# Pass 0 of a hybrid attention, mixture-of-experts and recurrence kernel: order of the rotated tiles, the high parts and block 1's rows on ScalarE

## Chip, cores and metric

The kernel runs on one core of a Trainium2 chip. The metric is the device time of one execution in microseconds, median over runs. Before the change: 504.67 us, median of 3 runs (503.02 to 505.32).

## The reference, cut

The input x is 2 x 1024 rows of 128 columns. Four layers follow one another, each added to x: linear attention with 16 heads of 8, a mixture of 16 experts (top 4) with a shared part, a gated recurrence, and the mixture again. The two parts that pass 0 of the kernel works on are these:

```
x = x + attn(layernorm(x))          # q, k rotated, relu; vk = sum(v_pad * k); num = vk . q; out = num / den
x = x + ffn(layernorm(x))
x = x + recurrence(layernorm(x))
x = x + ffn(layernorm(x))

# attn: q = relu(rope(x Wq)), k = relu(rope(x Wk)), v = x Wv, then (vk . q) / den, times Wo
# ffn:  y = sum over chosen experts of w * (silu(x G_e) * (x U_e)) D_e, plus the shared expert
```

## The kernel before, in words

The 2048 rows are four blocks (0 to 3) of 512 rows, each four tiles of 128. The feed-forward weights, routed and shared together, are cut into 25 units of 128 hidden columns. A pass is one block through the 25 units of one feed-forward layer; there are eight passes. In every unit TensorE computes a gate product G and an up product U into PSUM (three 512-column matmuls each, since fp32 is split into a high and a low part), ScalarE takes silu of G, VectorE (GpSimd for the first four units of pass 0) multiplies it by U, VectorE multiplies the routed ones by the expert weights (`hid`, L954), ScalarE rounds the result to its high part (`hid_hi`, L593), GpSimd subtracts it to get the low part (`hid_lo`, L444), and TensorE adds the down product (three more 512-column matmuls). `hid_sb` has two buffers, `hid_hi` and `hid_lo` five.

Beside the units each engine runs side work, written as generators that yield the unit at which the next step is due. `beside(sides, u)` runs, side after side in the order of the list, every step due by u; so the order of instructions of an engine is fixed in the program, and each engine takes its own in that order. Between engines only semaphores order anything.

In pass 0 (`first_ffn`) the side work is what remains of attention for blocks 2 and 3, and routing of block 1:

- Attention of a block has for each of its tiles a qkv product on TensorE (L1065, units 6 to 9 for block 2, 12 to 15 for block 3), two rotation products on VectorE (L707, L710) in the same unit, two rotation sums on GpSimd (L403, L405) behind the low part of units 2 to 5 and 11 to 14, and on ScalarE the values (`take_values`, L491) in the unit of the qkv product and the rotated tile (`keep_rotated`, L496) half a unit later. Then TensorE turns the four tiles of queries (L1084, units 10 and 16), ScalarE copies them (L505), and TensorE makes the kv product (L1075). Rotation buffers are double, and the qkv products of a block share one PSUM bank, or two in block 2, so the next waits until the values have been taken.
- Routing of block 1 (`late=True`) has a reciprocal root on GpSimd (L396), a row shift on VectorE (`zr_shift`, L771), four row activations on ScalarE (`zr`, L536), a turn on TensorE in unit 9 (L1034), copies to `xh` (L546, unit 10) and `zrT` (L550), the low part `xl` on VectorE (L781), the logits (L1148, unit 12), silu of them (`silu_logit`, L553), and then the ranking steps on VectorE.
- Weight pieces are rounded and split on ScalarE (L510) and GpSimd (L411) in between.

`first_ffn` on ScalarE runs for each unit: silu, the steps due by u - 0.5, in unit 6 the copy of block 0's expert weights `cwT` (L556, `beside([r0], UNITS)`), the high parts that `first_hids(u)` lists (one unit or more behind), and the steps due by u.

Of the kernel before, what the change touches and what calls it, by code (L numbers as in the profile page):

```python
# [8 lines left out]
BT = 4  # L9
# [12 lines left out]
UNITS = EU + -(-SHARED // P)  # L22
# [22 lines left out]
R_STATS, R_MV, R_POW, R_Z, R_TURN, R_OUT, R_LO, R_COPY, R_LOGIT, R_GUARD, R_SCORE = 0, 1, 1, 3, 7, 8, 8, 9, 10, 10, 10  # L45
R_RANK, R_TURN_CW, R_CW_OUT = (11, 12, 13, 14, 15, 16, 17, 18, 19, 20), 22, 23
B_EARLY, B_LATE = (8, 9, 10, 12, 13, 14, 15), (18, 19, 20, 21, 22, 23, 24)
A_QKV, A_TURN, A_KV = {2: (6, 7, 8, 9), 3: (12, 13, 14, 15)}, {2: 10, 3: 16}, {2: 11, 3: 17}
# [4 lines left out]
FIRST_C = 6  # L53
FIRST_HIDS = {0: (), 1: (0,), 2: (1,), 3: (), 4: (), 5: (), 6: (2,), 7: (3,), 8: (4,), 9: (5, 6), 10: (7,), 11: (8, 9), 12: (10, 11)}
FIRST_DOWNS = {0: (), 1: (), 2: (), 3: (), 4: (), 5: (), 6: (), 7: (1,), 8: (2,), 9: (3,), 10: (4,), 11: (5, 6), 12: (7,),
               13: (8, 9), 14: (10, 11)}
LATE, LATE_RANK, LATE_STATS, LATE_RSTD, LATE_SHIFT, LATE_Z = 2, 1, -1, 1, 7, 7
M_TURN, M_SUM, M_STATS, M_MV, M_POW, M_Z, M_TURN_Z, M_OUT = 1, 2, 4, 5, 6, 8, 11, 12
M_GATE, M_SIG, M_G, M_SCAN, M_MIX, M_X = 13, 14, 15, (17, 18), 21, 22
F_FOLD, F_OUT = 17, 18  # L60
# [4 lines left out]
def hybrid_kernel(nc, A, out):  # L65
# [4 lines left out]
    with ctx:  # L70
# [36 lines left out]
        def qkv_of(a):  # L107
            return (qk_of[a], v_of[a]) if a < 2 else (qk_of[0], v_of[0])
# [91 lines left out]
        def bank(b):  # L200
            return ps[:, b, :]
# [11 lines left out]
        half, quarter = BT * E // 2, BT * GROUPS  # L213
# [61 lines left out]
        def qkv_bank(a, t):  # L275
            return (2, 3, PS_A, PS_B)[t] if a < 2 else PS_B if (a, t) == (2, 1) else PS_A

        def started(steps):
            return [steps, next(steps)]

        def beside(sides, u):

            for side in sides:
                while side[1] <= u:
                    side[1] = next(side[0], 2 * UNITS)

        def first_hids(u):
            return FIRST_HIDS.get(u, (u - 1,))
# [14 lines left out]
        def first_product(u):  # L303

            return hid_sb[:, u % 2, :] if u in SHARED_AT else first_act(u)
# [5 lines left out]
        def product_done(p, u):  # L311


            w, through = (u - 2, p) if u >= 2 else (UNITS - 1 - u, p - 1)
            if w in SHARED_AT:
                return hid_ready, through * UNITS + w + 1
            return act_ready, through * EU + routed_units(w) + 1
# [5 lines left out]
        def pieces(split, at, first):  # L323

            for n in range(first, 3 * PIECES):
                yield at[n - SPLIT]
                split(n)
# [149 lines left out]
        def _(act):  # L477
# [4 lines left out]
            def take_values(a, t):  # L482
                n = a * BT + t
                src, rstd = bank(qkv_bank(a, t)), attn_ln.of(attn_ln.rstd, a)[:, t:t + 1]
                v_a = qkv_of(a)[1]
                if t == 0:
                    act.wait_ge(attn_ln.rstd_ready, a + 1)
                    if a >= 2:
                        act.wait_ge(q_turned, max(a, 1))
                act.wait_ge(rot_mul, 2 * n + 2)  # L490
                nc.scalar.activation(v_a[:, t, 0:D], src[:, 2 * D:3 * D], ACT.Identity, scale=rstd).then_inc(v_ready, 1)  # L491

            def keep_rotated(a, t):
                n, rstd, qk_a = a * BT + t, attn_ln.of(attn_ln.rstd, a)[:, t:t + 1], qkv_of(a)[0]
                act.wait_ge(rot_ready, n + 1)
                nc.scalar.activation(qk_a[:, t, :, :], rot[:, t % 2, :, :, :].rearrange("p a b d -> p a (b d)"),  # L496
                                     ACT.Relu, scale=rstd).then_inc(qk_ready, 1)
# [5 lines left out]
            def queries(a):  # L503
                act.wait_ge(q_turned, a + 1)
                nc.scalar.activation(qT[:, a % 2 * BLK:(a % 2 + 1) * BLK], bank(q_banks[a]), ACT.Copy).then_inc(qT_ready, 1)  # L505
# [6 lines left out]
            def attention(a):  # L512
                for t in range(BT):
                    yield A_QKV[a][t]
                    take_values(a, t)
                    yield A_QKV[a][t] + 0.5
                    keep_rotated(a, t)
                yield A_TURN[a]
                queries(a)

            def att_copy(b, attT, src):
                act.wait_ge(att_turned, b + 1)
                nc.scalar.activation(attT[:, :], bank(src), ACT.Copy).then_inc(attT_ready, 1)

            def attend(b, at):
                yield at[4]
                att_copy(b, zT, PS_A)

            def route(r, slot, first=False, late=False):
                if not first:  # L530
                    for half in range(2):
                        yield (LATE_Z if late else R_Z + 1) + half
                        act.wait_ge(zr_shift_ready, r)
                        act.wait_ge(route_ln.rstd_ready, r + 1)
                        for t in range(half * BT // 2, (half + 1) * BT // 2):
                            nc.scalar.activation(zr[:, t, :], x_tok[:, ds(slot * BT + t, 1), :].rearrange("p t d -> p (t d)"),  # L536
                                                 ACT.Identity, bias=zr_shift[:, t:t + 1],
                                                 scale=route_ln.of(route_ln.rstd, r)[:, t:t + 1]).then_inc(route_ln.z_ready, 1)
                yield R_OUT + late * LATE
                act.wait_ge(zr_turned, r + 1)  # L540
                if first:
                    nc.scalar.activation(zrT[:, :], bank(PS_B), ACT.Copy).then_inc(zrT_ready, 1)
                    act.wait_ge(zrT_ready, 1)
                    nc.scalar.activation(xh[:, ds(slot * BLK, BLK)], zrT[:, :], ACT.Copy).then_inc(xh_ready, 1)
                else:
                    nc.scalar.activation(xh[:, ds(slot * BLK, BLK)], bank(PS_B), ACT.Copy).then_inc(xh_ready, 1)  # L546
                yield R_COPY + late * LATE
                if not first:
                    act.wait_ge(xl_ready, r + 1)
                    nc.scalar.activation(zrT[:, :], bank(PS_B), ACT.Copy).then_inc(zrT_ready, 1)  # L550
                yield R_SCORE + late * LATE
                act.wait_ge(logit_out, LOGIT_STEPS * (r + 1))
                nc.scalar.activation(silu_logit[:, :], neg_abs, ACT.Silu).then_inc(scores_ready, 1)  # L553
                yield R_CW_OUT + late * LATE_RANK
                act.wait_ge(cw_turned, r + 1)
                nc.scalar.activation(cwT[:, ds(slot * BLK, BLK)], psB_bf, ACT.Copy).then_inc(routed, 1)  # L556
# [32 lines left out]
            def hid_high(p, u, first):  # L589
                act.wait_ge(hid_ready, p * UNITS + u + 1)  # L590
                if not first or u >= HBUF:
                    act.wait_ge(down_done, p * UNITS + u + 1 - HBUF)
                nc.scalar.activation(hid_hi[:, u % HBUF, :], hid_sb[:, u % 2, :], ACT.Copy).then_inc(hi_ready, 1)  # L593

            def first_ffn(sides, r0):
                for u in range(UNITS):
                    if u:
                        act.wait_ge(g_ready, u + 1)
                        if u >= 2:
                            act.wait_ge(*product_done(0, u))  # L600
                        nc.scalar.activation(silu_sb[:, u % 2, :], bank(PS_G[u % 2]), ACT.Silu).then_inc(silu_ready, 1)
                    beside(sides, u - 0.5)
                    if u < POOL_PRODUCTS:
                        act.wait_ge(u_ready, u + 1)
                        nc.scalar.activation(first_product(u), bank(PS_U[u % 2]), ACT.Copy).then_inc(u_copied, 1)
                    if u == FIRST_C:
                        beside([r0], UNITS)
                    for v in first_hids(u):
                        hid_high(0, v, True)
                    beside(sides, u)  # L610
                hid_high(0, UNITS - 1, True)
# [23 lines left out]
            for a in range(2):  # L635
                for t in range(BT):
                    values(a, t)
            queries(0)
            r0 = started(route(0, 0, True))
            weight_hi(0)  # L640
            queries(1)
# [11 lines left out]
            act.wait_ge(g_ready, 1)  # L653
            nc.scalar.activation(silu_sb[:, 0, :], bank(PS_G[0]), ACT.Silu).then_inc(silu_ready, 1)
            beside([r0], R_SCORE)
            first_ffn([started(attention(2)), started(attention(3)), started(attend(2, B_LATE)), started(route(1, 1, late=True)),
                       started(pieces(weight_hi, PIECE_HI_AT, SPLIT + 1))], r0)
            ffn(1, [started(leave(1, False)), started(route(2, 2)), started(attend(3, B_EARLY))])
            act.wait_ge(folded, FOLDED)
# [752 lines left out]
```

## Time and profile before

| | before |
|---|---|
| median of 3 runs | 504.67 us (503.02 to 505.32) |
| the profiled execution | 505.09 us, span 503.3 us, mean granted clock 0.997 |
| TensorE busy | 488.1 us (97%), 2346 matmuls |
| VectorE busy | 377.6 us (75%) |
| ScalarE busy | 305.4 us (61%) |
| GpSimd busy | 321.5 us (64%) |
| pass 0, from its first matmul to pass 1's first | 31.2 to 104.08 us |

Times in the trace count from the start of the span. A row of a timeline gives start, duration, engine, line, operation, what is written from what, and how often; in brackets the engine's idle time just before, and what ended it. A 512-column matmul is shown with 0.39 us, but the next one starts 0.23 us after it, since they are pipelined.

### The profile page before, as it was taken

Reading aid. Unit: us, or ns where it says so; the run is one execution under the profiler, and the core shown is the slowest. Engines: PE = TensorE matmul, PEld = TensorE weight load, DVE = VectorE, ACT = ScalarE, POOL = GpSimd, SP = SyncE. Lnnn points to the kernel's source line nnn. Section 1 sums busy time; section 2 is a strip of 40 time slices with the busy share of each in tenths; the row PEclk is TensorE's granted clock in tenths of the full one; section 3 lists DMA queues with packets and bytes.
Section 4 is the critical chain, followed back from the end, with each engine's and each line's share of the span. In section 5 each row is a group of like instructions: output and inputs, shape, how many; then the busy total and the mean of one; then the engine's idle time right before and its main releaser. Section 6 shows DMA issues by size and latency. Waiting matters only on the chain.

```text
span 503.3 us, 8449 instructions
## 1 busy us (share of the span) xinstructions
PE 488.1 (97%) x2346; PEld 396.7 (79%) x2362; DVE 377.6 (75%) x975; ACT 305.4 (61%) x567; POOL 321.5 (64%) x311
## 2 busy tenths in 40 slices
PE   8899897999999999999999999999999999999996
PEld 5776676888888887888888887888888888888884
DVE  6687675867778778968888777968888679856664
ACT  4766855556545676457665677457765665565553
POOL 6798787766556675567655675567555665656663
PEclk9999998999999999999999999999999999999999
DMA  8440000000000000000000000000000000000000
GB/s 285 123 132 27 8 20 0 1 1 1 0 1 1 1 2 2 1 1 0 0 0 0 0 0 0 0 0 0 0 0 0 22 1 1 0 23 21 1 1 21
DMA packets 9135, 8.77 MB, mean 17 GB/s; under 512 B 1795, under 2 KB 6932, under 8 KB 9108
## 3 DMA queue, kind: packets, MB, share of 16 engines
q1 hardware_dynamic: 8436, 7.99, 5.3%
q10 hardware_dynamic: 672, 0.46, 0.3%
q8 instruction: 12, 0.20, 0.2%
q14 instruction: 15, 0.12, 0.1%
HBM read 7.40 MB, written 1.05 MB: 17 GB/s over the span
## 4 chain that ended last, share of the span: by engine, by line
PE 85%; POOL 7%; issue 3%; DVE 2%; ACT 1%; DMA 1%; POOLq 0%; DVEq 0%; ACTq 0%
PE ps L1200 26%; PE ps L1206 24%; PE ps L1205 24%; POOL hid_lo L444 3%; PE ps L1034 2%; PE ps L1148 1%; POOL rot L403 1%; POOL rot L405 1%; PE ps L1204 1%; PE ps L1117 1%; PE ps L1202 1%; DMA w_qkv<-w_qkv_dram 1%; PE ps L1186 1%; PE ps L1185 1%; PE ps L1101 1%
## 5 line engine op out<-in xcount | busy, mean ns | idle before, releaser
L444 POOL TENSOR_TENSOR hid_lo<-hid_sb,hid_hi 128x512 fp32r<-128x512 f32 x199 | 257.2, 1293 | 165.3 <-ACT hid_hi L593 165.1
L618 ACT ACTIVATE silu_sb<-ps 128x512 f32<-128x512 f32 x175 | 104.1, 595 | 94.0 <-PE ps L1206 93.1
L973 DVE TENSOR_TENSOR act_sb<-ps,silu_sb 128x512 f32<-128x512 f32 x164 | 112.8, 688 | 62.9 <-PE ps L1206 30.3
L593 ACT ACTIVATE hid_hi<-hid_sb 128x512 fp32r<-128x512 f32 x200 | 125.4, 628 | 50.0 <-DVE hid_sb L954 42.1
L954 DVE TENSOR_TENSOR hid_sb<-ps,act_sb 128x512 f32<-128x512 f32 x166 | 113.5, 684 | 7.5 <-POOL hid_lo L444 2.9
L1200 PE MATMUL ps<-xh,gate_proj_hi 128*128 128x512 f32 (+1 forms) x200 | 86.3, 432 | 0.0
L1200 PE MATMUL ps<-xh,up_proj_hi 128*128 128x512 f32 (+1 forms) x200 | 81.4, 407 | 0.3 <-DVE z L973 0.3
L1200 PE MATMUL ps<-hid_hi,down_proj_hi 128*128 128x512 f32 x200 | 78.2, 391 | 0.2 <-POOL hid_lo L444 0.2
L1206 PE MATMUL ps<-xh,up_proj_lo 128*128 128x512 f32 (+1 forms) x200 | 78.1, 390 | 0.0
L1205 PE MATMUL ps<-xl,up_proj_hi 128*128 128x512 f32 (+1 forms) x200 | 78.0, 390 | 0.0
L1206 PE MATMUL ps<-xh,gate_proj_lo 128*128 128x512 f32 (+1 forms) x192 | 75.2, 392 | 0.0
L1205 PE MATMUL ps<-xl,gate_proj_hi 128*128 128x512 f32 (+1 forms) x192 | 75.1, 391 | 0.0
L1206 PE MATMUL ps<-hid_hi,down_proj_lo 128*128 128x512 f32 x177 | 69.0, 390 | 0.0
L1205 PE MATMUL ps<-hid_lo,down_proj_hi 128*128 128x512 f32 x177 | 68.9, 389 | 0.0
L1200 PEld LDWEIGHTS ps<-xh,up_proj_hi 128*128 128x128 f32 x200 | 37.9, 189 | 8.1 <-DVE z L973 0.5
L1200 PEld LDWEIGHTS ps<-hid_hi,down_proj_hi 128*128 128x128 f32 x200 | 37.5, 188 | 8.5 <-POOL hid_lo L444 0.6
L1206 PEld LDWEIGHTS ps<-xh,up_proj_lo 128*128 128x128 f32 x200 | 37.7, 188 | 8.2
L1205 PEld LDWEIGHTS ps<-xl,up_proj_hi 128*128 128x128 f32 x200 | 37.7, 189 | 7.8
L1200 PEld LDWEIGHTS ps<-xh,gate_proj_hi 128*128 128x128 f32 x200 | 37.8, 189 | 7.6 <-issue 1.0
L1206 PEld LDWEIGHTS ps<-xh,gate_proj_lo 128*128 128x128 f32 x192 | 36.2, 188 | 7.8
L1205 PEld LDWEIGHTS ps<-xl,gate_proj_hi 128*128 128x128 f32 x192 | 36.4, 190 | 7.3 <-issue 1.0
L1206 PEld LDWEIGHTS ps<-hid_hi,down_proj_lo 128*128 128x128 f32 x177 | 33.2, 188 | 7.1
(213 smaller groups left out, 579.9 us busy)
## 6 DMA issues: line engine op xcount, KB each, us to landing
stage<-gate_proj_dram SPq DMA_DIRECT2D x5, 320.0 KB, 3.8
stage<-up_proj_dram SPq DMA_DIRECT2D x5, 320.0 KB, 3.1
stage<-down_proj_dram SPq DMA_DIRECT2D x5, 320.0 KB, 4.5
out_dram<-xcur SPq DMA_DIRECT2D x4, 256.0 KB, 2.3
x_tok<-x_dram SPq DMA_DIRECT2D x3, 256.0 KB, 6.3
sin_t<-sin_dram SPq DMA_DIRECT2D x2, 256.0 KB, 4.9
x_tok<-x_dram ACTq DMA_DIRECT2D x1, 256.0 KB, 4.7
cos_t<-cos_dram SPq DMA_DIRECT2D x2, 128.0 KB, 4.3
```

Of the source, the lines that this page charges most:

```text
L403: nc.gpsimd.tensor_tensor(rot[:, t % 2, :, 0, :], rot_a[:, t % 2, :, 0, :], rot_b[:, t % 2, :, 1, :], ALU.add)
L405: nc.gpsimd.tensor_tensor(rot[:, t % 2, :, 1, :], rot_a[:, t % 2, :, 1, :], rot_b[:, t % 2, :, 0, :], ALU.add).then_inc(rot_ready, 1)
L444: nc.gpsimd.tensor_tensor(hid_lo[:, u % HBUF, :], hid_sb[:, u % 2, :], hid_hi[:, u % HBUF, :].bitcast(f32), ALU.subtract).then_inc(lo_read ...
L593: nc.scalar.activation(hid_hi[:, u % HBUF, :], hid_sb[:, u % 2, :], ACT.Copy).then_inc(hi_ready, 1)
L618: nc.scalar.activation(silu_sb[:, u % 2, :], bank(PS_G[u % 2]), ACT.Silu).then_inc(silu_ready, 1)
L954: nc.vector.tensor_tensor(hid_sb[:, u % 2, :], bank(PS_C), first_act(u) if first else act_sb[:, u % 2, :], ALU.mult)\
L973: nc.vector.tensor_tensor(dst, bank(PS_U[u % 2]), silu_sb[:, u % 2, :], ALU.mult).then_inc(told, 1)
L1034: last = nc.tensor.transpose(ps[:, dst_bank, t * P:(t + 1) * P], src(t), ident[:, :])
L1101: last = nc.tensor.matmul(ps[:, dst, t * HEADS:(t + 1) * HEADS], q_t(b, t), kv[:, b // 2, D:KVW], start=True, stop=True)
L1200: nc.tensor.matmul(dst, W_hi[w][:, cols], hi, start=start, stop=False)
L1205: nc.tensor.matmul(dst, W_hi[w][:, cols], lo, start=False, stop=False)
L1206: return nc.tensor.matmul(dst, W_lo[w][:, cols], hi, start=False, stop=stop)
```

## The change

In the copy of the attention steps on ScalarE the rotated tile t - 1 is kept in the unit of tile t, behind the high parts of that unit and ahead of tile t's values; only the last one of a block stays half a unit after its values, ahead of the high parts. Block 1's row shift on VectorE is due in unit 5 (before: 7), its four row activations on ScalarE at 5.5 and 6 (before: 7 and 8). In `first_ffn` on ScalarE the copy of `cwT` in unit 6 stands ahead of the steps due at 5.5, and the routing of block 1 is first in the list of sides.

```diff
-LATE, LATE_RANK, LATE_STATS, LATE_RSTD, LATE_SHIFT, LATE_Z = 2, 1, -1, 1, 7, 7
+LATE, LATE_RANK, LATE_STATS, LATE_RSTD, LATE_SHIFT, LATE_Z = 2, 1, -1, 1, 5, 5.5
@@ attention(a) on ScalarE
                 for t in range(BT):
                     yield A_QKV[a][t]
+                    if t:
+                        keep_rotated(a, t - 1)
                     take_values(a, t)
-                    yield A_QKV[a][t] + 0.5
-                    keep_rotated(a, t)
+                yield A_QKV[a][BT - 1] + 0.5
+                keep_rotated(a, BT - 1)
                 yield A_TURN[a]
                 queries(a)
@@ route(r, slot, first, late) on ScalarE
-                        yield (LATE_Z if late else R_Z + 1) + half
+                        yield LATE_Z + 0.5 * half if late else R_Z + 1 + half
@@ first_ffn(sides, r0) on ScalarE
+                    if u == FIRST_C:
+                        beside([r0], UNITS)
                     beside(sides, u - 0.5)
                     if u < POOL_PRODUCTS:
                         act.wait_ge(u_ready, u + 1)
                         nc.scalar.activation(first_product(u), bank(PS_U[u % 2]), ACT.Copy).then_inc(u_copied, 1)
-                    if u == FIRST_C:
-                        beside([r0], UNITS)
@@
-            first_ffn([started(attention(2)), started(attention(3)), started(attend(2, B_LATE)), started(route(1, 1, late=True)),
+            first_ffn([started(route(1, 1, late=True)), started(attention(2)), started(attention(3)), started(attend(2, B_LATE)),
                        started(pieces(weight_hi, PIECE_HI_AT, SPLIT + 1))], r0)
```

## Rows read from the trace of the kernel before

**Rows 1.** Windows of core 0: columns us, busy per engine, granted clock, DMA.

```profile
85.00:490.00 405.00, 405.00 (x1907) 332.88 (x1920) 312.88 (x762) 246.25 (x450) 249.43 (x215) 1.00 0.01 3
```

**Rows 2.** Waits of TensorE, 30 to 110 us: total us, times, longest us.

```profile
PE ps L1084 <- ACT qk L496: 3.9, 2, 2.8
```

**Rows 3.** Timeline of TensorE in pass 0, round its stops and behind two of them.

```profile
51.88 0.40 PE L1204 MATMUL ps<-hid_lo,down_proj_hi 128*128 128x512 f32 x1
53.58 0.66 PE L1034 MATMUL ps<-ident,zr 128*128 128x128 f32 x4 [1.30 <-ACT zr L536]
...
56.56 0.40 PE L1204 MATMUL ps<-hid_lo,down_proj_hi 128*128 128x512 f32 x1
58.09 0.66 PE L1084 MATMUL ps<-ident,qk 128*128 128x128 f32 x4 [1.14 <-ACT qk L496]
...
59.98 0.39 PE L1200 MATMUL ps<-hid_hi,down_proj_hi 128*128 128x512 f32 x1
...
72.34 0.81 PE L1065 MATMUL ps<-w_qkv,xT 128*128 128x384 f32 x2
...
74.84 0.40 PE L1204 MATMUL ps<-hid_lo,down_proj_hi 128*128 128x512 f32 x1
75.49 0.91 PE L1065 MATMUL ps<-w_qkv,xT 128*128 128x384 f32 x2 [0.26 <-ACT v_pad L491]
...
78.08 0.39 PE L1204 MATMUL ps<-hid_lo,down_proj_hi 128*128 128x512 f32 x1
81.22 1.12 PE L1084 MATMUL ps<-ident,qk 128*128 128x128 f32 x4 [2.75 <-ACT qk L496]
...
84.45 0.39 PE L1200 MATMUL ps<-hid_hi,down_proj_hi 128*128 128x512 f32 x1
```

**Rows 4.** Windows of one microsecond behind the last stop, columns as in rows 1.

```profile
81.00:82.00 1.00, 0.78 (x5) 0.79 (x5) 0.81 (x4) 0.68 (x2) 0.24 (x1) 0.50 0.00 0
```

**Rows 5.** Chain that ended last, in order of time: start us, us, what.

```profile
48.87 1.29 POOL hid_lo L444
...
51.00 1.11 issue
```

**Rows 6.** Timeline of ScalarE in units 6 to 8, and one row of unit 18.

```profile
44.88 0.63 ACT L593 ACTIVATE hid_hi<-hid_sb 128x512 fp32r<-128x512 f32 x1 [1.28 <-DVE hid_sb L954]
46.45 0.37 ACT L491 ACTIVATE v_pad<-ps,attn_rstd 128x128 f32<-128x128 f32 x1 [0.94 <-DVE rot_b L710]
...
47.75 0.51 ACT L496 ACTIVATE qk<-rot,attn_rstd 128x256 f32<-128x256 f32 x1 [0.45 <-POOL rot L405]
48.17 0.62 ACT L593 ACTIVATE hid_hi<-hid_sb 128x512 fp32r<-128x512 f32 x1
48.72 0.37 ACT L491 ACTIVATE v_pad<-ps,attn_rstd 128x128 f32<-128x128 f32 x1
48.99 0.87 ACT L536 ACTIVATE zr<-x_tok,zr_shift,route_rstd 128x128 f32<-128x128 f32 x2
49.76 0.73 ACT L510 ACTIVATE down_proj_hi<-stage 128x640 fp32r<-128x640 f32 x1
50.39 0.58 ACT L601 ACTIVATE silu_sb<-ps 128x512 f32<-128x512 f32 x1
...
89.17 0.63 ACT L593 ACTIVATE hid_hi<-hid_sb 128x512 fp32r<-128x512 f32 x1 [1.56 <-DVE hid_sb L954]
```

**Rows 7.** Timeline of VectorE in units 8 and 14.

```profile
51.00 0.69 DVE L973 TENSOR_TENSOR z<-ps,silu_sb 128x512 f32<-128x512 f32 x1 [1.65 <-ACT silu_sb L601]
...
51.94 0.41 DVE L710 TENSOR_TENSOR rot_b<-ps,sin_t 128x256 f32<-128x256 f32 x1
...
74.58 0.17 DVE L809 TENSOR_TENSOR ps<-ps,quad 128x16 f32<-128x16 f32 x1
...
75.49 0.68 DVE L954 TENSOR_TENSOR hid_sb<-ps,act_sb 128x512 f32<-128x512 f32 x1
```

**Rows 8.** Timeline of GpSimd, the reciprocal root for block 1.

```profile
42.62 1.01 POOL L396 TENSOR_TENSOR route_rstd<-route_vpe,neg_half 128x4 f32<-128x4 f32 x1
```

## The prediction

> **What bounds the kernel now.** I read the windows first, then who waits for whom, then TensorE's timeline round each wait, and last the chain that ended last. After 85 us TensorE is busy in all of the span but its last few microseconds [rows 1], so whatever is gained or lost before that moves the end by the same amount, and nothing the other engines do there shows. The change touches pass 0 only. In pass 0 TensorE waits for ScalarE in two kinds of places: for the rotated tiles `qk` (L1084, two waits, 3.9 us) [rows 2] and for block 1's rows `zr` (L1034, 1.3 us) [rows 3]. The timeline gives the whole price of each stop, taking 0.23 us from the start of a 512-column matmul to the next start (51.88 is followed by a free slot at 52.11) [rows 3]:
> - the turn of `zr` in unit 9: free at 52.11, starts at 53.58: 1.47 us;
> - the turn of block 2's queries in unit 10: free at 56.79, starts at 58.09: 1.30 us;
> - the fourth product of block 3, before unit 16: free at 75.07, starts at 75.49: 0.42 us, behind `v_pad`;
> - the turn of block 3's queries in unit 16: free at 78.31, starts at 81.22: 2.91 us.
>
> Behind the last stop the granted clock is 0.50, the lower of its two levels (1.2 GHz) [rows 4]; TensorE had then been without work since 78.31. From the turn's start to the start of the next high down product takes 3.23 us there (81.22 to 84.45), and 1.89 us for the same sequence behind the second stop, at full clock (58.09 to 59.98) [rows 3]. The low clock costs 1.34 us. All four stops and the clock together are 1.47 + 1.30 + 0.42 + 2.91 + 1.34 = 7.44 us, the most that the change can give.
>
> The chain says why ScalarE is late: in units 7 to 9 and 13 to 15 it is a ring with no TensorE in it. `hid_lo` on GpSimd 1.29 us from 48.87, two rotation sums until 51.00 (0.84), then "issue" 1.11 us, and `hid_lo` again, 3.27 us after the last [rows 5]. The "issue" is ScalarE: the rotated tile (L496) starts at 47.75, right behind the sums, and `hid_hi` (L593) only at 48.17 behind it; no wait for VectorE's `hid_sb` stands in its row [rows 6], so the order alone puts it there. GpSimd waits for `hid_hi`, and the next rotation sums wait behind `hid_lo`. TensorE's own work in such a unit is 2.73 us (nine 512-column matmuls and one qkv product, 72.34 to 75.07 [rows 3]), so the ring of 3.27 falls behind by 0.54 per unit.
>
> **The change, part by part.**
>
> 1. High parts ahead of the rotated tile. Nothing is added; 6 of the 8 rotated tiles in pass 0 move behind `hid_hi` of the next unit. That cuts the ring: `hid_hi` now needs only VectorE and silu. The next ring through ScalarE is silu, product on VectorE, rotation products on VectorE, values (L491), silu of the next unit. Its steps: silu to product 0.61 (50.39 to 51.00), product to last rotation product 0.94 and its own 0.42 (51.00, 51.94) [rows 6, 7], about 0.03 to the values, and 0.27 from values to the next instruction (48.72 to 48.99): 2.27 us, or 2.9 where a 0.63 us weight piece stands in between. That is about TensorE's 2.73, not above it for long.
>
> 2. Block 1's row shift in unit 5 and its rows in unit 5.5 and 6. The four row activations (0.77 us a pair, from 48.99 to the weight piece at 49.76) leave units 7 and 8, so silu of unit 8 comes 0.77 earlier. They cost nothing where they go, if what covers them stays: ScalarE sits idle for 1.28 us before `hid_hi` at 44.88, from 43.60, and for 0.94 us before the values at 46.45, from 45.51 [rows 6]. The shift needs the reciprocal root, which GpSimd ends at 43.63 [rows 8]; shift to about 43.85, first pair to 44.75, just ahead of `hid_hi` at 44.88; second pair from about 45.45 to 46.3, ahead of the values at 46.45. On VectorE the shift stands in front of unit 6's first `hid`, which must start near 44.15 (44.88 less its 0.69 and a handover) for another reason, TensorE's combine product behind `cwT`; the shift is over by 43.85, so it is covered. Were the cover gone, each pair would cost 0.77. With the rows ready before 46.2 the turn of `zr` at 52.11 waits for nothing: 1.47 gained.
>
> 3. The copy of block 0's weights `cwT` moves ahead of the half step; nothing stood in that half step in unit 6 before, so it stays where it is. In unit 10 the copy of `xh` now goes ahead of the queries' copy: 0.5 us earlier for the one, later for the other by as much, and the queries' copy is wanted only a unit later by block 2's kv product. In unit 12 `silu_logit` stands ahead of block 3's first values and waits for VectorE's logits: the values are about a microsecond later (an estimate: four VectorE steps on 64 columns and the silu). The second qkv product of block 3 waits for them. It is due 3.4 us after the first (2.73 and one more down product of 0.69); the values are done 0.85 + 0.66 + 1.05 + 0.37 and some handovers after the first, about 3.0 to 3.2. I take 0 for it, and up to 0.6 for the range.
>
> **Block 2 in numbers.** Silu of unit 8 at 50.39 - 0.77 = 49.62. By the ring of 2.27, silu of unit 9 at 51.9. `hid_hi` of tile 5 follows 0.5 later at 52.4 and takes 0.62; `hid_lo` from 53.08 for 1.27, the sums 0.84, so 55.2; the rotated tile 0.51, and TensorE can turn at 55.77. TensorE gets there at 52.11 + (56.79 - 53.58) = 55.32. The stop is 0.45 instead of 1.30. Start of the turn: 58.09 to 55.77, 2.32 us gained.
>
> **Block 3 in numbers.** Its third qkv product goes from 72.34 to 70.02 [rows 3]. The chain from there: 0.85 until VectorE reads it (its 0.81 and a handover), rotation products 0.66, the ranking steps in front of `hid` 0.91 (74.58 to 75.49) [rows 7], `hid` 0.68, `hid_hi` 0.63, `hid_lo` 1.26, sums 0.84, rotated tile 0.51, and five handovers of 0.05 each: 6.59, so 76.6. TensorE itself needs 78.31 - 0.42 - 72.34 = 5.55 and is there at 75.57; the fourth qkv product no longer waits, since its predecessor's values are done at 70.02 + 0.85 + 0.66 + 0.03 + 0.37 = 71.9 and it is due at 70.02 + 2.73 = 72.75. The last stop is 1.0 us instead of 2.91, and the turn starts at 76.6 instead of 81.22: 4.6 us gained. Stops of 1.3 and 1.5 us kept the full clock (only the one of 2.91 was followed by the low level), so I count the 1.34 us of the clock as gained too.
>
> Here the Trainium skill has a rule. In "TensorE: Matmul & The Clock Gate", section "What's actually happening", the lower clock is the default and activity releases it, and that page of the Trainium skill adds that when it changes differs from run to run. By this rule the gain of 1.34 hangs on how TensorE's remaining stops fall, and half of it could stay; the trace bears out the rule as far as one stop goes.
>
> **Sum.** 4.6 + 1.34 = 5.95 us. The profiled run took 505.09 (span 503.3, 1.8 around it), which gives 499.1; it lies 0.42 above the median of 504.67, and from the median it is 498.7. I forecast 498.9.
>
> **Rivals.**
> - A: all stops vanish, 7.44 us: 497.5. For it: the last rotated tile of a block still stands ahead of `hid_hi`, so it isn't late by its own place. Against it: the two residual waits, worked out above, are set by TensorE's and VectorE's own times. Chance 0.08.
> - B: the clock still falls in or behind the stop in unit 16. Then 4.6 us: 500.3. Against: a stop of 1 us. Chance 0.10.
> - C: the order of ScalarE alone is not what holds block 3: GpSimd has weight pieces between the low parts of units 8 to 11, or the later values hold up the second and third qkv product. Then block 2's 2.32 and a clock that holds or not: 501.4 to 502.7; near 502. Chance 0.11.
> - D: slower. `hid_hi` now stands in front of the rotated tile and the values, and waits for VectorE's `hid`. At 89.17 such a wait was 1.56 us [rows 6]. If that came in each of the eight units, the ring is 2.27 + 1.56 = 3.83 against 3.27: 8 x 0.56 = 4.5 us lost, less 1.47 for the rows: 508. It decides from a wait of 1.0 us per unit on (3.27 - 2.27). Against: in units 8 to 16 VectorE has idle time of its own, most of it behind silu and `hid_lo`, which both come earlier. Chance 0.04.
> - E: it does nothing (within half a per cent), because a wait of the same length takes the old one's place, such as the values behind a later qkv product: 504. Chance 0.05.
>
> The forecast itself, 498.0 to 500.0, has 0.62.
>
> **Range and chances.** The ends come from the unknowns: 7.44 gained and 0.7 for the scatter of runs (503.02 to 505.32 before) gives 496.6 at the low end; the high end takes in B and most of C: 502.3. About half a per cent (2.5 us) is what a measurement of this kernel can tell from no change. Faster by more than that (below 502.1): forecast, A, B and half of C: 0.86. Within: 0.10. Slower: 0.04.
>
> **What the profile after would show.** Step 1 is right if `hid_lo` (L444) in units 7 to 9 no longer waits 1.1 us for `hid_hi` each time and the rotated tiles start behind it. Step 2 is right if the turn of `zr` starts without a wait at about 52.1, and `hid_hi` of unit 6 is still near 44.9. Block 2: queries turned near 55.8; block 3: near 76.6; pass 1 starts at about 98.1 instead of 104.08. The clock is right if no stretch shows a granted clock below 1.00. It is wrong if TensorE waits for `v_pad` in units 13 to 15, or if ScalarE waits more than 1 us per unit for `hid_sb`.

## The result, and the profile after

| | before | after |
|---|---|---|
| median | 503.94 us (503.02 to 505.32, 6 runs) | 499.81 us (499.36 to 500.24, 6 runs) |
| ratio to before | | 0.9913 (0.9894 to 0.9931) |
| the profiled execution | 505.09 us, span 503.3 | 499.46 us, span 497.6 |
| TensorE busy | 488.1 us (97%) | 486.3 us (98%) |

The change makes the kernel 4.1 us faster by the medians, 5.6 us by the two profiled executions. Why these differ is worked out below (the clock).

Who TensorE waits for in pass 0 (total us, times, longest us); it answers to [rows 2], where `qk` had 3.9 us. Block 1's rows (L1034 before, L1036 now) are no longer in the list:

```profile
PE ps L1086 <- ACT qk L496: 1.8, 2, 1.0
PE ps L1202 <- DVE z L975: 0.3, 1, 0.3
PE ps L1222 <- ACT cwT L558: 0.3, 1, 0.3
PE ps L1206 <- POOL hid_lo L444: 0.2, 1, 0.2
PE ps L1067 <- ACT v_pad L491: 0.2, 1, 0.2
```

TensorE's timeline round the same places as [rows 3]: the last down products ahead of the two long stops that are left, and what starts behind them. TensorE is free at 55.09 + 0.23 = 55.32 in unit 10 and at 75.71 + 0.23 = 75.94 in unit 16.

```profile
51.69 0.60 PE L1036 MATMUL ps<-ident,zr 128*128 128x128 f32 x4
52.50 0.91 PE L1067 MATMUL ps<-w_qkv,xT 128*128 128x384 f32 x2 [0.21 <-ACT v_pad L491]
...
55.09 0.40 PE L1206 MATMUL ps<-hid_lo,down_proj_hi 128*128 128x512 f32 x1
56.26 0.65 PE L1086 MATMUL ps<-ident,qk 128*128 128x128 f32 x4 [0.77 <-ACT qk L496]
...
73.22 0.81 PE L1067 MATMUL ps<-w_qkv,xT 128*128 128x384 f32 x2
...
75.71 0.40 PE L1206 MATMUL ps<-hid_lo,down_proj_hi 128*128 128x512 f32 x1
77.09 0.66 PE L1086 MATMUL ps<-ident,qk 128*128 128x128 f32 x4 [0.98 <-ACT qk L496]
...
79.66 1.14 PE L1077 MATMUL ps<-v_pad,qk 128*128 128x144 f32 x8
```

The turn of `zr` (51.69) has no wait. Behind it stands a stop that was not there before: the fourth qkv product of block 2 waits for `v_pad` and starts at 52.50, 0.32 us late (in the trace of before it follows 0.49 us behind the start of that turn). The turn of block 2's queries comes at 56.26 (58.09 before), 0.94 us after TensorE was free, the fourth qkv product of block 3 at 73.22 without a wait, and the turn of block 3's queries at 77.09 (81.22 before), 1.15 us after TensorE was free. The three stops are 2.41 us together; the four before were 6.10. From the turn of block 3's queries to the kv product it takes 2.57 us; before, it was 3.92 (81.22 to 85.14), at the low clock [rows 4]. The stretch that answers to it is at full clock:

```profile
77.00:78.00 1.00, 0.91 (x6) 0.87 (x7) 0.96 (x8) 0.78 (x3) 0.37 (x1) 1.00 0.00 0
```

The old ring [rows 5, 6] is gone: the rotated tile stands behind `hid_hi`, and `hid_lo` follows the rotation sums directly.

```profile
46.90 0.37 ACT L491 ACTIVATE v_pad<-ps,attn_rstd 128x128 f32<-128x128 f32 x1
47.17 0.59 ACT L603 ACTIVATE silu_sb<-ps 128x512 f32<-128x512 f32 x1
47.64 0.63 ACT L595 ACTIVATE hid_hi<-hid_sb 128x512 fp32r<-128x512 f32 x1
48.37 0.51 ACT L496 ACTIVATE qk<-rot,attn_rstd 128x256 f32<-128x256 f32 x1
49.18 0.37 ACT L491 ACTIVATE v_pad<-ps,attn_rstd 128x128 f32<-128x128 f32 x1 [0.29 <-DVE rot_b L712]
49.44 0.73 ACT L510 ACTIVATE down_proj_hi<-stage 128x640 fp32r<-128x640 f32 x1
50.07 0.59 ACT L603 ACTIVATE silu_sb<-ps 128x512 f32<-128x512 f32 x1
```

```profile
47.87 0.47 POOL L405 TENSOR_TENSOR rot<-rot_a,rot_b 128x128 f32<-128x128 f32 x1
48.35 1.28 POOL L444 TENSOR_TENSOR hid_lo<-hid_sb,hid_hi 128x512 fp32r<-128x512 f32 x1
...
51.26 1.28 POOL L444 TENSOR_TENSOR hid_lo<-hid_sb,hid_hi 128x512 fp32r<-128x512 f32 x1 [0.78 <-ACT hid_hi L595]
```

One row I had not expected is VectorE's shift for block 1. It took 0.15 us before (48.60), when GpSimd was idle; here it takes 1.51 and ends together with GpSimd's weight piece, and unit 6's `hid` starts behind it:

```profile
43.19 1.51 DVE L773 SCALAR_TENSOR_TENSOR zr_shift<-route_mv,route_rstd 128x4 f32<-128x4 f32 x1 [0.60 <-POOL route_rstd L396]
44.62 0.68 DVE L956 TENSOR_TENSOR hid_sb<-ps,act_sb 128x512 f32<-128x512 f32 x1
```

```profile
42.15 1.01 POOL L396 TENSOR_TENSOR route_rstd<-route_vpe,neg_half 128x4 f32<-128x4 f32 x1
43.13 1.55 POOL L411 TENSOR_TENSOR up_proj_lo<-stage,up_proj_hi 128x640 fp32r<-128x640 f32 x1
```

I could have read this price in the trace of before. In pass 0 the shift took 0.15 us, but in the six later passes that have one it took 1.24 or 1.25 us, each time from 0.06 or 0.07 us behind the start of a `hid_lo` of GpSimd to its end. Two of these rows of before, in which the delay shows nowhere, since TensorE had work all the time:

```profile
285.13 1.24 DVE L771 SCALAR_TENSOR_TENSOR zr_shift<-route_mv,route_rstd 128x4 f32<-128x4 f32 x1
```

```profile
285.06 1.28 POOL L444 TENSOR_TENSOR hid_lo<-hid_sb,hid_hi 128x512 fp32r<-128x512 f32 x1
```

The 5.63 us between the two profiled executions are, in the order of time: 0.44 us from an opening in which nothing was changed (pass 0's first matmul at 30.76, 31.20 before), 3.69 us from the stops, 1.35 us from the clock, and 0.15 us between the kv product and pass 1.

### The profile page after: what moved, and what is told of

It is laid out like the page before. It is cut to its first block, busy times and chain, and to the rows that moved or that the text cites. A ratio compares the mean times of both kernels' runs of the same rounds, so it can differ in the third digit from the quotient of the medians.

```text
span 497.6 us, 8465 instructions
## 1 busy us (share of the span) xinstructions
PE 486.3 (98%) x2362; PEld 395.9 (80%) x2362; DVE 378.4 (76%) x975; ACT 305.3 (61%) x567; POOL 321.1 (65%) x311
## 4 chain that ended last, share of the span: by engine, by line
PE 85%; POOL 9%; issue 2%; DVE 2%; ACT 1%; DMA 1%; POOLq 0%; DVEq 0%; ACTq 0%
PE ps L1202 25%; PE ps L1208 24%; PE ps L1207 24%; POOL hid_lo L444 4%; PE ps L1036 2%; PE ps L1150 1%; POOL rot L403 1%; POOL rot L405 1%; PE ps L1206 1%; PE ps L1119 1%; PE ps L1204 1%; DMA x_tok<-x_dram 1%; PE ps L1188 1%; PE ps L1187 1%; PE ps L1103 1%
```

## The experiments

In what follows "before" and "after" are the two kernels, and names such as `keep_only` stand for variants of them; their edits are shown in short. All were profiled, so two distances can be compared that are free of chance in the opening: from the first matmul of pass 0 to the turn of block 2's queries, and to that of block 3's.

| kernel | first matmul | to block 2's queries | to block 3's queries | median us |
|---|---|---|---|---|
| before | 31.20 | 26.89 | 50.02 | 503.2 or 504.7 to 506.2 |
| before_again | 30.82 | 26.90 | 50.00 | 505.10 (503.18 in the profile) |
| after | 30.76 | 25.50 | 46.33 | 499.81 |
| after_again | 31.73 | 25.49 | 46.31 | 499.91 |
| shift_pool | 31.63 | 24.62 | 45.43 | 499.20 |
| shift_scalar | 31.08 | 24.61 | 45.43 | 499.08 |
| keep_only | 30.90 | 26.40 | 47.68 | 500.95 |
| rows_only | 31.16 | 27.93 | 51.09 | 504.84 |
| keep_all | 30.82 | 26.44 | 47.52 | 501.35 |
| sides_old | 30.92 | 26.29 | 47.58 | 500.88 |
| cw_old | 31.27 | 29.07 | 49.91 | 503.88 |
| best3 | 31.76 | 24.61 | 44.76 | 498.17 |

### The kernel before, once more: does the clock fall each time?

> The kernel before, once more, to see single executions. If the lower clock behind TensorE's last stop in pass 0 (2.9 us) comes in some executions only, its times fall into two groups about 1.3 us apart, near 503.2 and 504.6 us, with mean granted clocks near 1.000 and 0.997. If the clock falls in every execution, there is one group. In its profile all four stops are there, 1.5, 1.3, 0.4 and 2.9 us.

Measured: 12 executions, 503.18 to 503.35 us (four) and 504.82 to 505.72 us (eight), nothing in between. Over all three batches of these runs the kernel before was executed 60 times, 24 times between 503.05 and 503.40 us (mean granted clock 0.998 or 1.000) and 36 times between 504.72 and 506.22 us (0.992 to 0.997). The profiled one was of the first group. It has all stops, the last one of the same length as in [rows 3], and no low clock:

```profile
80.82 0.66 PE L1084 MATMUL ps<-ident,qk 128*128 128x128 f32 x4 [2.71 <-ACT qk L496]
...
83.40 1.14 PE L1075 MATMUL ps<-v_pad,qk 128*128 128x144 f32 x8
```

```profile
81.00:82.00 1.00, 1.00 (x7) 0.88 (x7) 0.41 (x1) 0.78 (x2) 0.63 (x1) 1.00 0.00 0
```

From the turn to the kv product it takes 2.58 us, against 3.92 with the low clock. So the stop makes the fall possible and not certain, and the median of before is a mixture, which moved between 503.9 and 505.1 us from batch to batch. I had expected two groups 1.3 us apart. The second starts 1.3 us above the first, but reaches further: it again has two parts, near 504.9 us with a mean clock of 0.996 or 0.997 and near 505.6 us with 0.994 or 0.995; the profile with the fall (505.09 us, 0.997) is of the first. What the others lose more was in no profiled execution and stays open. Against the group without a fall the change gains 3.4 us, against the other 4.9 to 6.4.

### The changed kernel once more, and the shift

> The changed kernel, once more, beside the next two. About 499.8 us; stops of 0.9 us in front of block 2's queries and 1.4 us in front of block 3's, no low clock behind them, and a row shift of 1.5 us on VectorE that ends with GpSimd's weight piece.

Measured 499.91 us (499.52 to 500.41, 6 executions), ratio 0.9902 (0.9880 to 0.9923). The shift took 1.49 us, the two distances are those of after within 0.02 us, and no stretch behind the stop is at the low clock. All as expected, but for the stop in front of block 3's queries: 0.97 us of idle time, where 1.4 was expected. The mean clocks of the twelve executions of after in both batches are 0.998 to 1.000, as in the group of before without a fall.

In shift_pool the shift is made on GpSimd, and VectorE's is taken out:

```diff
@@ route on GpSimd
                 rstd(route_ln, r)
+                if late:
+                    nc.gpsimd.tensor_tensor(zr_neg[:, :], route_ln.of(route_ln.mv, r)[:, :, 0], neg_one[:, :], ALU.mult).then_inc(zr_neg_ready, 1)
+                    pool.wait_ge(zr_neg_ready, 1)
+                    pool.wait_ge(route_ln.rstd_ready, r + 1)
+                    nc.gpsimd.tensor_tensor(zr_shift[:, :], zr_neg[:, :], route_ln.of(route_ln.rstd, r), ALU.mult).then_inc(zr_shift_ready, 1)
```

> The changed kernel with block 1's row shift made on GpSimd in two small operations behind the reciprocal root, instead of one on VectorE. Theory: the shift on VectorE (1.51 us where the kernel before shows 0.15) sits out GpSimd's weight piece and holds unit 6's hid product back by 0.94 us, and that delay goes through the whole ring. Then hid starts near 43.7 (after: 44.62), block 2's queries are turned 0.9 us earlier, block 3's 0.9 us earlier, and the time is 0.9 us less, 498.9. Rival: the delay is taken up by idle time further down, hid is earlier but the queries' turns stay, and the time is that of the changed kernel within 0.2 us.

Measured: 499.20 us (498.71 to 499.48), 0.7 less than after_again beside it; both distances shorter by 0.87 and 0.88 us. The delay of the shift goes through the ring undiminished, as the theory said; the rival is out.

In shift_scalar it stays on VectorE, with a scalar operand (the condition that limits this to block 1 is not printed):

```diff
-                    nc.vector.scalar_tensor_tensor(out=zr_shift[:, :], in0=route_ln.of(route_ln.mv, r)[:, :, 0], scalar=-1.0,
-                                                   in1=route_ln.of(route_ln.rstd, r), op0=ALU.mult, op1=ALU.mult)
+                        for t in range(BT):
+                            last = nc.vector.tensor_scalar(zr_shift[:, t:t + 1], route_ln.of(route_ln.mv, r)[:, t, 0:1],
+                                                           route_ln.of(route_ln.rstd, r)[:, t:t + 1], -1.0, ALU.mult, ALU.mult)
```

> The changed kernel with block 1's row shift on VectorE as four tensor_scalar operations of one column, whose second factor is a scalar operand, so that each has one SBUF tensor as input and not two. If the 1.5 us come from an instruction with two SBUF tensors beside a running GpSimd instruction, these four take 0.3 to 0.5 us together, hid is 0.7 to 0.9 us earlier and the time about 0.8 us less than after. If any VectorE instruction on SBUF sits out the GpSimd instruction, the last of the four ends at 44.7 as before and the time is that of after within 0.2 us.

Measured: 499.08 us (498.64 to 499.45), both distances as in shift_pool. VectorE's four operations beside the same weight piece, which started at 43.45 and was running all the time:

```profile
43.51 0.58 DVE L775 TENSOR_SCALAR zr_shift<-route_mv,route_rstd 128x1 f32<-128x1 f32 x4 [0.62 <-POOL route_rstd L396]
44.04 0.69 DVE L962 TENSOR_TENSOR hid_sb<-ps,act_sb 128x512 f32<-128x512 f32 x1
```

```profile
43.45 1.55 POOL L411 TENSOR_TENSOR up_proj_lo<-stage,up_proj_hi 128x640 fp32r<-128x640 f32 x1
```

0.58 us in place of 1.5 (0.3 to 0.5 was expected). So it isn't "any VectorE instruction on SBUF": the one with two SBUF tensors as inputs sat out GpSimd's running instruction, the ones with one tensor and a scalar did not. The edit also changed the operation, from SCALAR_TENSOR_TENSOR to TENSOR_SCALAR, but that was not it: in after, a SCALAR_TENSOR_TENSOR with one input in PSUM and 16 times the columns took 0.22 us beside a weight piece of GpSimd:

```profile
65.24 0.22 DVE L794 SCALAR_TENSOR_TENSOR ps<-ps,neg_logit 128x64 f32<-128x64 f32 x1
```

```profile
64.89 1.59 POOL L411 TENSOR_TENSOR up_proj_lo<-stage,up_proj_hi 128x640 fp32r<-128x640 f32 x1
```

The Trainium skill speaks of this in "GPSIMD Engine Reference", section "8. Key points": GpSimd shares its SBUF interfaces with VectorE and contends with VectorE instructions that have two SBUF inputs. The trace agrees, and gives the size: up to the rest of the GpSimd instruction (1.5 us for four elements a partition). The product of the kv sum with the head mask (L727) fits in: it has two SBUF inputs, too, and took 1.17 us before and 0.67 us after on 144 columns, each time beside a GpSimd instruction, where the sum ahead of it, with a PSUM input, took 0.31.

### Each part alone

keep_only is before with the new `attention(a)` of ScalarE and nothing else:

```diff
                     yield A_QKV[a][t]
+                    if t:
+                        keep_rotated(a, t - 1)
                     take_values(a, t)
-                    yield A_QKV[a][t] + 0.5
-                    keep_rotated(a, t)
+                yield A_QKV[a][BT - 1] + 0.5
+                keep_rotated(a, BT - 1)
```

> The kernel before with the new place of the rotated tiles alone; block 1's shift and rows stay in units 7 and 8. By the rings of the prediction: the turn of zr still waits (about 1.4 us), silu of unit 8 stays 0.77 us later than with the rows moved, block 2's queries are turned 0.8 us earlier than before and block 3's about 3.1 us earlier, the clock stays up. Time 500.2 us, so this part alone brings most of the change. Rival: the two parts need each other, and without the rows' move block 2 gains nothing and block 3 less than 2 us: over 501.5 us.

Measured 500.95 us (500.90 to 501.75), ratio 0.9934 (0.9911 to 0.9956); the rival, over 501.5 us, is out. The part alone does bring most: 2.34 of the 3.69 us up to block 3's queries. It is 0.75 us short of the number I gave. 0.3 of that is at block 2's queries (0.5 us gained, 0.8 expected): the shift in unit 7 now lies beside a `hid_lo` of GpSimd and takes 0.61 us instead of 0.15, ending with it, and the first pair of rows behind it comes later. The other 0.46 lies between the two turns (21.28 us, 20.83 in after) and belongs, I think, to the order of the sides; sides_old below has the same 21.29.

rows_only is after with the old `attention(a)`:

```diff
-                    if t:
-                        keep_rotated(a, t - 1)
                     take_values(a, t)
-                yield A_QKV[a][BT - 1] + 0.5
-                keep_rotated(a, BT - 1)
+                    yield A_QKV[a][t] + 0.5
+                    keep_rotated(a, t)
```

> The kernel before with the rows' part alone (shift in unit 5, rows in 5.5 and 6, order of sides and place of the copy of cwT as after), the rotated tiles where they were. If the old ring of 3.27 us holds the queries, the wait for zr only moves on to the queries' turn and the 0.94 us that the shift costs VectorE comes on top: 0.9 us slower than before, execution by execution (504.1 us at full clock, about 506 us where the clock falls). Rival: the parts add up; then the 1.47 us of the zr stop are gained less 0.94, and it is 0.5 us faster than before.

Measured 504.84 us (504.15 to 506.20, 12 executions), in two groups, seven from 504.15 to 504.95 and five from 505.88 to 506.20. Block 2's queries are 1.04 us later than before, block 3's 1.07 us: the theory's 0.9, and not the rival's gain of 0.5. By these distances the rows' part alone loses. By its time it can't be told from before (ratio 1.0016, 0.9998 to 1.0033), since both are mixtures. The times of the two groups are near the expected ones, but the first, expected at full clock, is not: the mean clocks of all twelve executions are 0.994 to 0.997. The wait for `zr` moved on to the queries:

```profile
52.07 0.60 PE L1034 MATMUL ps<-ident,zr 128*128 128x128 f32 x4
53.38 0.91 PE L1065 MATMUL ps<-w_qkv,xT 128*128 128x384 f32 x2 [0.71 <-ACT v_pad L491]
...
59.09 0.65 PE L1084 MATMUL ps<-ident,qk 128*128 128x128 f32 x4 [2.74 <-ACT qk L496]
...
63.93 1.14 PE L1075 MATMUL ps<-v_pad,qk 128*128 128x144 f32 x8
...
82.25 0.66 PE L1084 MATMUL ps<-ident,qk 128*128 128x128 f32 x4 [1.74 <-ACT qk L496]
```

The stop of 2.74 us ahead of 59.09 brought the low clock this time into block 2: from 59.09 to the kv product at 63.93 it took 4.84 us, where before took 3.26 (58.09 to 61.35). But these 1.58 us cost nothing at the end: the stop in front of block 3's queries was 1.0 us shorter (1.74 us of idle time, 2.75 before), and the one for `v_pad` ahead of unit 16 (0.42 us before) was gone. A low clock ahead of a stop that another engine sets was free here.

### The exception, the order of the sides, and the copy of cwT

keep_all takes the exception away, so that the last rotated tile of a block, too, stands behind the high parts:

```diff
@@ attention(a) on ScalarE
-                yield A_QKV[a][BT - 1] + 0.5
-                keep_rotated(a, BT - 1)
                 yield A_TURN[a]
+                keep_rotated(a, BT - 1)
                 queries(a)
```

> The changed kernel without its exception: the last rotated tile of each block, too, stands behind the high part (and in unit 10 behind the copy of xh). On ScalarE 0.5 to 1.0 us of work comes ahead of it in unit 10, and in unit 16 the high part and its wait for VectorE. Block 2's queries are turned 1.0 us later than after, block 3's 1.5 us later: 501.3 us. Rival: the stop was set by GpSimd's sums alone, ScalarE has room, and it is as after, 499.9 us.

Measured 501.35 us (501.06 to 501.73): block 2's queries 0.94 us later than after, block 3's 1.19 (1.5 was expected). The exception is worth 1.2 to 1.5 us; TensorE waits for that tile, and not for the high part.

sides_old puts block 1's routing back behind attention in the list:

```diff
-            first_ffn([started(route(1, 1, late=True)), started(attention(2)), started(attention(3)), started(attend(2, B_LATE)),
+            first_ffn([started(attention(2)), started(attention(3)), started(attend(2, B_LATE)), started(route(1, 1, late=True)),
```

> The changed kernel with block 1's routing last in the list of sides on ScalarE, where it was. In unit 6 the values of block 2's first tile then come ahead of the second pair of rows, so silu of unit 7 is 0.7 us later; in unit 12 the values of block 3's first tile no longer stand behind silu_logit and are 1 us earlier. If the ring is what counts, the first sets the time: 0.7 us slower than after, 500.6 us. If silu_logit ahead of the values was what kept block 3's last stop at 1.2 us, it is faster than after by some tenths: 499.5 us.

Measured 500.88 us (500.66 to 501.57), 1.0 us slower than after, 0.3 more than expected. Block 2's queries are 0.79 us later, as worked out, block 3's 1.25. The additional 0.46 is, by my reading, a place that I had called free: in unit 10, `xh` is copied behind the queries again, VectorE's `xl` and the `hid` behind it come later, and GpSimd, which in after has low parts, weight pieces and sums without a gap from 55.63 to 70.6, is late with the low parts of unit 11. It waits 0.42 us for their high parts:

```profile
61.06 2.55 POOL L444 TENSOR_TENSOR hid_lo<-hid_sb,hid_hi 128x512 fp32r<-128x512 f32 x2 [0.42 <-ACT hid_hi L595]
```

VectorE's shared product of unit 13 then waits 0.61 us for a low part:

```profile
67.97 0.68 DVE L956 TENSOR_TENSOR hid_sb<-ps,z 128x512 f32<-128x512 f32 x1
69.27 0.69 DVE L975 TENSOR_TENSOR hid_sb<-ps,silu_sb 128x512 f32<-128x512 f32 x1 [0.61 <-POOL hid_lo L444]
```

```profile
67.02 0.68 DVE L956 TENSOR_TENSOR hid_sb<-ps,z 128x512 f32<-128x512 f32 x1
67.85 0.69 DVE L975 TENSOR_TENSOR hid_sb<-ps,silu_sb 128x512 f32<-128x512 f32 x1
```

In after (the last fence) it follows `hid` with no wait shown. That this is the path from `xh` was read from the two traces and not tried by itself.

cw_old puts the copy of `cwT` behind the half step again:

```diff
@@ first_ffn on ScalarE
-                    if u == FIRST_C:
-                        beside([r0], UNITS)
                     beside(sides, u - 0.5)
+                    if u == FIRST_C:
+                        beside([r0], UNITS)
```

> The changed kernel with the copy of cwT in unit 6 behind the steps due at 5.5, where it was, so that it stands behind the first pair of rows and their wait for the shift (44.7 us). By the order, the copy is 2.9 us later, TensorE's combine and VectorE's hid of unit 6 about 1.9 us, and so are both query turns: 501.8 us. Rival: the copy's place is free of cost since TensorE has other work, and it is as after within 0.3 us.

Measured 503.88 us (502.90 to 504.37): nearly all of the gain gone, and 2.1 us more than I expected. The copy stands behind the first pair of rows and those behind the shift; TensorE's combine product waits 3.2 us, and then the clock falls, in the profiled execution and, to judge by their mean clocks of 0.993 to 0.996, in the other nine, too:

```profile
46.73 0.40 PE L1222 MATMUL ps<-cwT,expert_of 128*128 128x512 bf16 x1 [3.21 <-ACT cwT L558]
...
56.75 0.60 PE L1036 MATMUL ps<-ident,zr 128*128 128x128 f32 x4
...
60.34 0.66 PE L1086 MATMUL ps<-ident,qk 128*128 128x128 f32 x4 [0.28 <-ACT qk L496]
...
81.18 0.66 PE L1086 MATMUL ps<-ident,qk 128*128 128x128 f32 x4 [1.00 <-ACT qk L496]
```

```profile
48.00:49.00 1.00, 1.00 (x3) 0.67 (x2) 1.00 (x3) 1.00 (x3) 0.40 (x1) 0.50 0.00 0
```

The combine product starts 2.91 us later than in after. From there to the turn of `zr`, with no wait in either, it takes 10.02 us (8.38 in after, 43.31 to 51.69): 1.64 us for the clock. The stops up to block 2's queries give back 0.98 us of it all (block 2's queries wait only 0.28 us), and the one in front of block 3's queries nothing (1.00 us of idle time, 0.98 in after), so both turns are 3.57 and 3.58 us later than in after. 2.91 less 0.98 is the 1.9 that I had expected of the order; I had left out what the stop does to the clock.

### A version that beats both

best3 is shift_scalar with GpSimd's last rotation sums of block 3 ahead of the low part of unit 14, and one ScalarE weight piece a unit later:

```diff
-A_ROT = {2: (2, 3, 4, 5), 3: (11, 12, 13, 14)}
+A_ROT = {2: (2, 3, 4, 5), 3: (11, 12, 13, 13)}
-PIECE_HI_AT = (0, 5, 7, 10, 11, 13, 15, 17, 18)
+PIECE_HI_AT = (0, 5, 7, 10, 11, 13, 16, 17, 18)
```

> The kernel shift_scalar, and in block 3 GpSimd's last rotation sums ahead of the low part of unit 14 instead of behind it, and ScalarE's weight piece of unit 15 in unit 16. The chain to the last stop then no longer runs through hid, hid_hi and hid_lo of unit 14: the sums end 0.7 us earlier, silu of unit 16 0.63 us earlier, and block 3's queries are turned about 0.7 us earlier than in shift_scalar. Time 498.4 us. Rival: the low part of unit 14 becomes the last, 0.8 us later than it was, and holds VectorE's next hid and the down products of units 16 and 17: no gain or a loss of up to 0.8 us.

Measured 498.17 us (498.12 to 498.90, 5 executions), ratio to before 0.9878 (0.9853 to 0.9904). Block 3's queries are 0.67 us earlier than in shift_scalar, and TensorE idles 0.32 us ahead of them:

```profile
76.52 0.66 PE L1092 MATMUL ps<-ident,qk 128*128 128x128 f32 x4 [0.32 <-ACT qk L496]
...
79.10 1.14 PE L1083 MATMUL ps<-v_pad,qk 128*128 128x144 f32 x8
```

It is 1.6 us faster than the changed kernel and 6.7 us by the medians than the kernel before beside it (504.84). What each of its two new edits brings alone was not tried.

## Why the prediction was right, and where it was not

**The direction and the size.** 498.9 was forecast, 499.81 measured. The time alone says little for the mechanism, since keep_only, keep_all and sides_old (500.9 to 501.4 us) lie in the stated range as well; the stops do. The bound (all of pass 0 ahead of 85 us, TensorE full behind it) held: pass 1 started 5.63 us earlier in the profiled execution, and that is the difference of the times. That these 5.63 us come near the 5.95 of the sum is partly luck: 0.44 of them is the opening, and 1.35 is there because the profiled execution of before was one of those with a fall.

**The rings.** The old ring of 3.27 us and its way through ScalarE's order were read correctly: keep_only, keep_all and rows_only each moved both query turns the way the rings say, by 0.8 us less than forecast at most. The new ring of 2.27 us is in the trace: from the values at 46.90 to those at 49.18 in 2.28 us, over a weight piece to those at 52.08 in 2.90, as forecast, then 2.55 to 54.63, where two `hid` products stand ahead of unit 9's product on VectorE.

**Block 2's stop.** 0.45 us was forecast, 0.94 measured (free at 55.32, turn at 56.26), and TensorE itself came 0.44 us later than forecast, counted from pass 0's first matmul, since it had waited for `v_pad` at 52.50. The step that failed is the sentence on VectorE's shift: "the shift is over by 43.85, so it is covered". It was over at 44.70 in a trace that runs 0.44 us earlier, so `hid` came 0.91 us later than by that step (44.62, where 44.15 less 0.44 was due). The shift had been priced at its 0.15 to 0.2 us beside an idle GpSimd; in unit 6 it stands beside a weight piece. shift_pool and shift_scalar take away exactly this: 0.87 to 0.90 us at both turns. With them the wait for `v_pad` is gone, too, and the stop in front of block 2's queries is 0.52 and 0.55 us (0.35 and 0.38 us of idle time), near the forecast.

**Block 3's stop.** The chain from the third qkv product was worked out as 6.59 us. It is 6.59 in after (70.50 to 77.09), and term by term: VectorE reads at 71.36, `hid` at 72.94, `hid_hi` at 73.65, `hid_lo` at 74.36, the rotated tile at 76.52. The turn came 0.9 us late because its start did, and for nothing else. The gain in stops was 3.69 us and not 4.6.

**What was placed at nothing.** The copy of `cwT` "stays where it is" only because it was moved with the rows; cw_old shows 3.6 us behind that. The `xh` copy ahead of the queries' was not free but, if the reading above is right, a gain of 0.46 us, in a chain through GpSimd that I had not followed. The later values in unit 12, which I had put at 0 to 0.6 us, cost nothing: the second qkv product of block 3 (66.86) shows no wait.

**The clock.** That the low clock vanishes with the stop was right: neither of the two profiles of after has a low stretch, and the mean clocks of the ten other executions (0.998 to 1.000) give no sign of one. That it was worth 1.34 us was wrong as a rule, since by the mean clocks it was there in 36 of 60 executions of before. The rule of the Trainium skill that I cited, in "TensorE: Matmul & The Clock Gate", that the moment differs from run to run, bears this out; I used it for after and should have used it for before. That median and profiled execution of before lay 0.42 us apart was a sign of it.

**The rivals.** D (slower) did not come: ScalarE's waits for `hid_sb` in units 8 to 16 stay at or under 0.67 us, under the point of 1.0. B is out, since no low clock followed the stop in unit 16; C and E, since block 3's queries came 3.69 us earlier; A needed all stops gone.

## What to carry to other kernels

In an in-order queue look at what stands ahead of the instruction that another engine's ring needs, not at the queue's busy share: putting six 0.5 us instructions behind their neighbours shortened a ring of 3.27 us to 2.3 to 2.9, and leaving two in their old place, since TensorE waits for them directly, was worth more than a microsecond. When a small instruction is moved into a gap, ask what the other engines run at that moment: a VectorE instruction with two SBUF tensors beside a long GpSimd instruction costs the rest of it. Look also at all executions of an instruction in the trace for its price, not at one: here six of seven said 1.24 us. And a move that loses alone (rows_only, its turns 1 us later) can gain with its partner, so parts are to be measured together and apart.

## What the runs showed of the hardware

- A VectorE instruction with two SBUF input tensors sits out a running GpSimd instruction: 1.48 to 1.51 us in place of 0.15 for 128 x 4, in all six profiles in which it started just behind the start of a weight piece (L411, 1.53 to 1.55 us), and 1.24 or 1.25 us beside a `hid_lo` of 1.29 in the later passes of before; with one tensor and a scalar operand, four of them took 0.58 us together.
- Behind a stop of TensorE of 2.7 to 2.9 us the lower level of the clock (1.2 GHz, granted clock 0.50) came in 36 of 60 executions of before; behind one of 3.2 us (cw_old) in 10 of 10, both by the mean clocks; behind the stops in pass 0 of after, keep_only, keep_all and sides_old, with up to 1.8 us of idle time, in none of the profiles. In the profiles a fall cost 1.34 us (before: 81.22 to 85.14 against 80.82 to 83.40), 1.58 (rows_only) and 1.64 (cw_old); where another engine set the next stop, it cost nothing.
